# Reciprocal roots by eight small DVE operations a step, in place of POOL's powers

## What was changed

POOL's powers and their exponent tile go. `pin` now holds the variance times a constant (HALF, negative). DVE takes a first value from the bits of the number with one operation and refines it twice, with seven more operations on 18 columns, placed between its others through the step; the last writes `pout`. One semaphore, `rstd`, takes the place of two.

```
+HALF = -0.5 / 3.375 ** 2
+SEED = float(0x5f3759df - 2 ** 30 - 2 ** 22)
...
-            pexp = s1("pexp", [P, NPW])
+            ny, nw, nq, nz, nb, nv = (s1(f"newton_{k}", [P, NPW]) for k in range(6))
...
 POOL, head of the step:
-                    if n is not None and (n.i is not None or n.c >= 1):
-                        m = n + -1
-                        pool.wait_ge(var_ready, m.at(1, 1))
-                        for k, used in ((XN, xn_done), (XN2, xn2_done)):
-                            if tile_of(k - 2) is not None:
-                                pool.wait_ge(used, tile_of(k - 2).at(1, 1))
-                        heads = H if tile_of(PV - 1) is not None else 1
-                        for a, b, done in ((H, NPW, rstd), (0, heads, rstd_h)):
-                            nc.gpsimd.tensor_tensor(pout[:, m.slot(2), a:b], pin[:, m.slot(2), a:b], pexp[:, a:b],
-                                                    ALU.pow).then_inc(done, 1)
                     t = tile_of(YY)
                     if t is not None:
                         pool.wait_ge(rg_done, t.at(1, 1))
-                        pool.wait_ge(rstd_h, n.at(1))
+                        pool.wait_ge(rstd, n.at(1))
...
 DVE:
+                def inverse_root(tile_of, m, k):
+                    h, y0 = pin[:, m.slot(2), :], ny[:, :]
+                    if k == 0:
+                        dve.wait_ge(var_ready, m.at(1, 1))
+                        wait(dve, newton, m.at(7))
+                        vec.tensor_scalar(y0.bitcast(I32), h.bitcast(I32), -0.5, SEED, ALU.mult, ALU.add
+                                          ).then_inc(newton, 1)
+                        return
+                    dve.wait_ge(newton, m.at(7, k))
+                    if k == 1:
+                        vec.tensor_tensor(nq[:, :], y0, y0, ALU.mult).then_inc(newton, 1)
+                    elif k == 2:
+                        vec.tensor_tensor(nw[:, :], nq[:, :], h, ALU.mult).then_inc(newton, 1)
+                    elif k == 3:
+                        vec.scalar_tensor_tensor(out=nb[:, :], in0=nw[:, :], scalar=5.0 / 3.0, in1=nw[:, :],
+                                                 op0=ALU.add, op1=ALU.mult).then_inc(newton, 1)
+                    elif k == 4:
+                        vec.scalar_tensor_tensor(out=nz[:, :], in0=nb[:, :], scalar=1.25, in1=y0,
+                                                 op0=ALU.add, op1=ALU.mult).then_inc(newton, 1)
+                    elif k == 5:
+                        vec.tensor_tensor(nq[:, :], nz[:, :], nz[:, :], ALU.mult).then_inc(newton, 1)
+                    elif k == 6:
+                        vec.tensor_tensor(nv[:, :], nq[:, :], h, ALU.mult).then_inc(newton, 1)
+                    else:
+                        for off, used in ((XN, xn_done), (XN2, xn2_done), (YY, y_done)):
+                            if tile_of(off - 2) is not None:
+                                dve.wait_ge(used, tile_of(off - 2).at(1, 1))
+                        vec.scalar_tensor_tensor(out=pout[:, m.slot(2), :], in0=nv[:, :], scalar=2.0 / 3.0, in1=nz[:, :],
+                                                 op0=ALU.add, op1=ALU.mult).then_inc(rstd, 1)
...
 in DVE's step, each between the operations named:
   0: after pin (L728), before rk (L735)
   1: after seen (L738), before swp, S (L745 to L750, every other step)
   2: before the mask round 0 (L647)      3 and 4: behind it, before y (L759)
   5: after y (L759), before junk (L764)  6 and 7: after junk, before nm (L775), posi (L781), mask round 1
```

More of the change, by code:

```diff
@@ L249, in build @@
             var_ready = sem("var_ready")
-            rstd, rstd_h = sem("rstd"), sem("rstd_h")
+            newton, rstd = sem("newton"), sem("rstd")
             nm1, nm2 = sem("nm1"), sem("nm2")
@@ L377, in _ @@
             def _(pool):
-                nc.gpsimd.memset(pexp[:, :], -0.5).then_inc(prep_p, 1)
-                nc.gpsimd.memset(pin[:, :, :], 1.0).then_inc(prep_p, 1)
+                nc.gpsimd.memset(pin[:, :, :], -1.0).then_inc(prep_p, 1)
                 nc.gpsimd.memset(V[:, :, :, :, :], 0.0).then_inc(prep_p, 1)
@@ L457, in weights @@
                 def weights():
-                    act.wait_ge(prep_p, 3)
+                    act.wait_ge(prep_p, 2)
                     act.wait_ge(wa_in, 16)
@@ L630, in weights @@
                                              ).then_inc(prep_v, 1)
-                dve.wait_ge(prep_p, 2)
+                dve.wait_ge(prep_p, 1)
                 def row(a, t):
@@ L666, in step @@
                     if n is not None:
-                        wait(dve, rstd_h, n.at(1, -1))
+                        wait(dve, rstd, n.at(1, -1))
                     w = tile_of(ROT)
@@ L706, in step @@
                         dve.wait_ge(ss_done, p.at(1, 1))
-                        z = vec.tensor_scalar(pin[:, m.slot(2), 0:H], pin[:, m.slot(2), 0:H], 1.0 / HD, GN_EPS,
+                        z = vec.tensor_scalar(pin[:, m.slot(2), 0:H], pin[:, m.slot(2), 0:H], HALF / HD, HALF * GN_EPS,
                                               ALU.mult, ALU.add)
@@ L728, in step @@
                                     z = vec.tensor_scalar(pin[:, m.slot(2), H + 1 - k:H + 2 - k],
-                                                          mv[:, k, w_.slot(2), 1:2], LN_EPS, None, ALU.add)
+                                                          mv[:, k, w_.slot(2), 1:2], LN_EPS, HALF, ALU.add,
+                                                          ALU.mult)
                         z.then_inc(var_ready, 1)
+                        inverse_root(tile_of, m, 0)
                     if r is not None:
@@ L739, in step @@
                                           ).then_inc(seen_done, 1)
+                    if m is not None:
+                        inverse_root(tile_of, m, 1)
                     c = tile_of(SCORE)
@@ L750, in step @@
                         vec.tensor_tensor(S4[:, 1, :], Sm, S4[:, 0, :], ALU.subtract).then_inc(s4_done, 1)
+                    if m is not None:
+                        inverse_root(tile_of, m, 2)
                     if c is not None:
                         mask_round(c, 0)
+                    if m is not None:
+                        inverse_root(tile_of, m, 3)
+                        inverse_root(tile_of, m, 4)
                     t = tile_of(PV)
@@ L760, in step @@
                                           ).then_inc(rg_done, 1)
+                    if m is not None:
+                        inverse_root(tile_of, m, 5)
                     if r is not None:
@@ L768, in step @@
                                                      accum_out=pos2[:, r.slot(4), k:k + 1]).then_inc(pos_f, 1)
+                    if m is not None:
+                        inverse_root(tile_of, m, 6)
+                        inverse_root(tile_of, m, 7)
                     for k, (off, done, used) in enumerate(((XN, nm1, xn_done), (XN2, nm2, xn2_done))):
@@ L852, in _ @@
                 pe.wait_ge(consts_in, 2 * 16)
-                pe.wait_ge(prep_p, 3)
+                pe.wait_ge(prep_p, 2)
                 def slots_transposed(a, done):
```

## The computation

```
def _layernorm(x, axis=-1, eps=1e-05):
    m = jnp.mean(x, axis=axis, keepdims=True)
    v = jnp.var(x, axis=axis, keepdims=True)
    return (x - m) / jnp.sqrt(v + eps)
...
    def _L0_xattn_ref(query, key, value, ...):
        q, k, v = ...                               # 16 heads of 16
        q = _xpos(q, downscale=False)
        k = _xpos(k, downscale=True)
        sim = jnp.einsum('bhnd,bhsd->bhns', q, k) * _decay_mask(L, H)[None]
        ret = jnp.einsum('bhns,bhsd->bhnd', sim, v)
        mu = ret.mean(axis=-1, keepdims=True)
        var = ret.var(axis=-1, keepdims=True)
        ret = (ret - mu) / jnp.sqrt(var + GN_EPS)
        gate = jax.nn.silu(query @ g_w.T + g_b)
        return ret * gate @ out_w.T + out_b
...
    x = x + jnp.tanh(g_xattn[0]) * _L0_xattn_ref(_layernorm(x), ctx_1024, ctx_1024, ...)
    x = x + jnp.tanh(g_ffn[0]) * _L0_ffn_ref(_layernorm(x), ...)     # top 2 of 8 experts, and a shared one
```

## Where the time went without the edit

| | before |
|---|---|
| time, median of 3 runs | 760.73 us |
| the profiled execution's own time / its span | 760.76 / 758.7 us |
| granted TensorE clock, mean of the span | 0.971 |
| busy: PE, DVE, ACT, POOL | 638.4, 489.6, 473.4, 472.8 us |
| busy from 120 to 380 us: PE, DVE, ACT, POOL | 207.7, 242.0, 190.3, 244.8 us |
| POOL's powers (L395), in all | 124.2 us in 78 instructions |

### One profiled run, no edit

One profiled execution on the slowest core, in us unless ns is written; L12 is line 12 of the kernel. 1 busy time (PEld: TensorE's weight loads), 2 busy tenths in 40 slices (PEclk: granted clock), 3 DMA queues, 4 the chain that ended last, 5 costly groups with the idle time before them and its releaser, 6 DMA issues. The chain is left out here.

```text
span 758.7 us, 22735 instructions
## 1 busy us (share of the span) xinstructions
PE 638.4 (84%) x7189; PEld 501.1 (66%) x7190; DVE 489.6 (65%) x1574; ACT 473.4 (62%) x997; POOL 472.8 (62%) x375
## 2 busy tenths in 40 slices
PE   2678887788788778887692799999999999999995
PEld 1456665666666566665581699977777777777774
DVE  5578999999999999999674344443333333333331
ACT  4667877777777777776550244456666666666663
POOL 3478899999999999999983000024444444444444
PEclk9899999999999999999896799999999999999998
DMA  6111112221221222221111631235555555555553
GB/s 239 57 57 56 58 45 84 86 62 62 83 74 51 83 83 61 64 64 50 47 40 49 210 106 48 68 82 85 83 82 77 79 82 83 83 77 79 81 78 42
DMA packets 46022, 58.47 MB, mean 77 GB/s; under 512 B 6130, under 2 KB 38514, under 8 KB 45428
## 3 DMA queue, kind: packets, MB, share of 16 engines
q1 hardware_dynamic: 31668, 39.12, 17.4%
q0 software_dynamic: 14304, 18.69, 15.6%
HBM read 34.91 MB, written 26.83 MB: 81 GB/s over the span
## 5 line engine op out<-in xcount | busy, mean ns | idle before, releaser
L1165 POOL DMA_INDIRECT out<-yb,xg x78 | 121.4, 1557 | 219.4 <-ACT yb L1215 215.1
L1399 PE MATMUL yD<-WFH,hs 128*128 (+1 forms) x832 | 153.2, 273 | 0.2 <-DVE hs L1283 0.2
L395 POOL TENSOR_TENSOR pout<-pin,pexp 128x2 f32<-128x2 f32 x78 | 124.2, 1603 | 24.2 <-DVE pin L728 23.6
L1283 DVE TENSOR_TENSOR hs<-hT,hs 128x512 f16<-128x512 f32 x78 | 53.9, 691 | 109.7 <-ACT hs L1197 109.7
L1399 PE MATMUL yD<-WFL,hs 128*128 (+1 forms) x416 | 113.4, 273 | 0.0
L1373 PE MATMUL uA<-WFH,xgs 128*128 x312 | 105.5, 379 | 0.4 <-issue 0.4
L1399 PEld LDWEIGHTS yD<-WFH,hs 128*128 128x128 f16 x832 | 81.4, 98 | 8.9 <-issue 0.5
L1186 ACT ACTIVATE g<-uA 128x512 f32<-128x512 f32 x78 | 46.6, 597 | 58.1 <-PE uA L1373 58.1
L445 POOL DMA_INDIRECT rows_by_expert<-xn,posi x64 | 65.6, 1025 | 17.3 <-issue 11.8
L647 DVE TENSOR_TENSOR sim<-bS,c 128x512 f32<-128x512 f32 x96 | 63.0, 684 | 10.4 <-PE bR L986 9.8
L1278 DVE TENSOR_TENSOR xgs<-xg_t,xgs 128x256 f16<-128x256 f32 x78 | 33.1, 424 | 46.8 <-ACT xgs L1177 46.4
(11 more groups left out here) (179 smaller groups left out, 1704.8 us busy)
## 6 DMA issues: line engine op xcount, KB each, us to landing
xg<-rows_by_expert SPq DMA_DIRECT2D x78, 129.0 KB, 2.9
stage<-wf_in SPq DMA_DIRECT2D x36, 256.0 KB
X<-x_in SPq DMA_DIRECT2D x32, 128.0 KB, 3.0
ctxb<-ctx_in SPq DMA_DIRECT2D x32, 128.0 KB
out<-X SPq DMA_DIRECT2D x32, 128.0 KB, 1.7
rows_by_expert<-pad_in SPq DMA_DIRECT2D x16, 129.0 KB, 3.5
rows_by_expert<-pad_in SPq DMA_DIRECT2D x1, 1806.0 KB, 7.9
out<-yb,xg POOLq DMA_INDIRECT x78, 3.9
```

The costliest lines, as they stand in the source:

```text
L395: nc.gpsimd.tensor_tensor(pout[:, m.slot(2), a:b], pin[:, m.slot(2), a:b], pexp[:, a:b], ALU.pow).then_inc(done, 1)
L1165: pool.indirect_dma_start(out_d[:, :], bass.IndirectOffsetOnAxis(ap=xg[:, j % RX, TK:TK + 1].bitcast(I32), axis=0), yb[:, j % RY, :], None ...
L1283: vec.tensor_tensor(flat(hs[:, p.slot(2), 1]), hidden(p, kind), flat(hs[:, p.slot(2), 0]), ALU.subtract).then_inc(h_lo, 1)
L1399: z = mm(yD[p.slot(2)][:, :], st, mo, start=k == 0 and q_ == 0, stop=k == FC - 1 and q_ == 2)
```

## Expected

POOL and DVE both full; relieved, POOL no longer bounds. DVE's 9.9 us plus 0.9 to 1.2 for new operations plus 0.2 to 0.5 collision make 11.0 to 11.6 us a step: +6 us, 767 us, 752 to 781 (8 in 10).

## On the chip

Change in run time: +10.2%.

| | before | after |
|---|---|---|
| time, median | 760.96 us | 838.82 us (837.39 to 839.42, 4 runs) |
| ratio, 95% interval | | 1.1019 (1.1000 to 1.1038) |
| profiled execution's own time / span | 760.76 / 758.7 us | 839.42 / 837.3 us |
| granted TensorE clock, mean | 0.971 | 0.915 |
| first instruction of the second part (PE `cnt`) | 419.7 us | 498.7 us |

The kernel became 10% slower. The second part takes 339 us in both (758.7 - 419.7 and 837.3 - 498.7), so the whole loss of 79 us is in the first.

What follows compares the result with a forecast made beforehand.

Steps and rivals of the forecast that it cites:

- DVE is as full as POOL and gives nothing up: First part, 120 to 380 us: DVE busy 242, POOL 245 of 260 us; DVE really needs about 9.9 of 11.1 us.
- The eight cost 0.9 to 1.2 us a step: Eight small DVE operations: independent ones about 0.08 us, those directly behind their input nearer 0.2, on the path.
- the 26 steps called packed: First part: about 0.25 us more in each of some 26 packed steps, plus less in the others: +6 us.
- The collision between POOL and DVE: POOL's SBUF work lengthening L697 and L704, 0.85 us a step lost; 0.2 to 0.5 us was to stay or move.
- The two tiny operations: DVE's L697 (664 ns, one element) and L704 (491 ns), claimed long only because POOL works on SBUF; 0.15 us each unhindered.
- the right victim: L794 on DVE, named with posi as where part of the collision might move; 0.2 to 0.5 us in all.
- DVE's waits for PE, 0.4 us a step, would be filled: DVE's slack: 0.2 us a step waiting for PE at L647, as much again before smaller groups.
- A step of 11.0 to 11.6 us, 767 us in all, 752 to 781: First part's step about 0.25 us longer, +6 us in all; range held 8 times in 10.
- The direction: Whole kernel: chances faster 0.35, the same 0.09, slower 0.56.
- The other side: POOL ahead, collisions and PE waits vanish, new operations hide at 0.1 us each: step 10.75, about 751 us; faster 0.35.
- The part after 420 us is untouched: Second part of the kernel, after 420 us: no change expected.

## Afterwards

### Why the prediction missed

The kernel went from 761 to 838.8 us. The main cause of these 78 us has two halves, each measured by a kernel of its own, and both fall on DVE, which bounded the first part before and after.

- The eight operations hold DVE for 1.2 us a step. Put on top of the kernel before, with their result unused, they made it 38.7 us longer.
- POOL, relieved of its powers, runs its SBUF operations at the moment when DVE subtracts for `q` (two operations of 128x512 a step, both inputs in SBUF), and holds it up. With only two of the eight operations left, the changed kernel still lost 37.9 us. With only a wait that keeps POOL off its `sim` multiply until `q` is done, the whole change came down from 838.8 to 798.6 us.

With both (two operations, and the wait) it stood at 768.2 us.

The prediction's steps:

- **DVE is as full as POOL and gives nothing up; it needs 9.9 of 11.1 us.** Nothing speaks against it, and no run shows a gain from freeing POOL: with two added operations and without the `q` collision the kernel took 768.2 us, above the 761 of before.
- **The eight cost 0.9 to 1.2 us a step.** Right at the upper end. From the starts in one step: about 0.23 us for the first behind its input, 0.1 and 0.09 for the next two, 0.31 for the pair behind the mask round (1.51 in place of 1.20 us from mask to `y`), 0.09, and 0.42 for the last two: 1.24 us. Two long operations of 0.60 us each in their place, on the kernel before, cost nearly the same (37.2 us). But 1.2 us times the 26 steps called packed is 31 us, and 38.7 came, as much as 1.2 us in 32 steps would make.
- **The collision between POOL and DVE "shrinks, but part of it stays, or moves to posi and L794: 0.2 to 0.5 us" a step** (L794 is DVE's subtraction for `q`). This step failed. The collision was 0.85 us before, and the forecast let it fall. The two tiny operations that POOL held up before did give back 0.8 us (664 to 149 ns and 491 to 201 ns), but `q` lost 2 x 532 ns = 1.06 us and `nm` (two operations of one element that read the root) 2 x 231 ns = 0.46 us a step. The collisions grew to about 1.5 us. The prediction named the right victim and then did not follow POOL's new order through the step: its `y` multiply starts 0.05 us after `nm`, and its `sim` multiply is released by ACT 0.4 us after `q` has begun.
- **DVE's waits for PE, 0.4 us a step, would be filled.** The old ones mostly were (at the mask multiply 3.8 us in 200 before, 0.3 after). But new idle time came that the sum has no term for: 1.40 to 1.54 us at the head of four of the five passes of the loop, with nobody to wait for, and 5.5 us in 200 of waiting for PE in front of `rk`.
- **A step of 11.0 to 11.6 us, 767 us in all, 752 to 781.** It came to 13.65 and 838.8 us. Of the 2.6 us a step, 1.24 is operations, 0.7 collisions (1.5 new less 0.8 given back), 0.35 the idle time at the head of a pass (1.40 / 4), and 0.4 the waits in front of `rk` (1.5 us in four steps). As about as much waiting for PE went away elsewhere (1.5 us in four steps before), some 0.3 us a step isn't placed. The direction was given only a chance of 0.56; two prices on the engine that has no slack, and no gain on any path, bore more.
- **The other side: POOL comes ahead and both old collisions vanish.** They did, nearly (149 and 201 ns are left of the two operations), and the kernel became slower all the same, for POOL now met `nm` and `q`.
- **The part after 420 us is untouched.** Right, 339 us in both.

The lower clock (0.88 in place of 0.99 from 120 to 380 us) is no main cause. The two long operations lost 37 us with a granted clock of 1.00 in this stretch, the eight unused ones 39 us at 0.98, and the kernel with the collision and two operations took 1.0 us a step more than the kernel before where both ran at 1.00. It does lengthen the full change by some us: all seven waits in front of `rk` from 160 to 360 us (5.5 us) stand behind a stretch in which the clock was down (0.50 to 0.69), and over the whole first part these waits grew from 1.4 to 11.8 us. With `sim` made to wait for `q` they were 1.4 us again. That PE's own waiting for `q` (26.2 us in 200, 2.1 before) brings the clock down fits, but no run isolates it.

### What to carry to other kernels

Move work only to an engine that has time: here it went from a POOL whose powers no run shows to have set the pace onto a DVE that was idle for 2.0 us in 44. Before an operation on POOL goes away, look at what DVE does beside it and what POOL will do there instead: a long instruction that hinders nobody may be what keeps two engines out of each other's way. A held-up instruction shows as busy, so compare means of the same line between traces, and match its end with the end of the other engine's instruction.

### What was not expected of the hardware

- POOL's powers (2.9 us on 128x16) hindered no DVE operation beside them, in the kernel before: `nm`, with two SBUF inputs, took 151 ns an operation wholly beside them, and `q` kept its 681 ns with its first half beside them. POOL's multiply of 128x512 held a DVE subtraction until the multiply was over (1.28 us a pair without it, 2.35 with it), and DVE held POOL's `WFL` in turn (1.16 to 1.60 us).
- DVE lost 1.4 to 1.7 us each time the loop of four steps came round, four times, in all four kernels with eight added operations (1886 DVE instructions, 41 to 42 packets of the q14 instruction queue), and never in those with two (1648 and 1652) or none (1574; 20 to 21 packets). It looks like the loading of a loop body that has grown too long, but no run isolates it.
- A DVE held up by POOL reached back to DVE by way of the clock: in the kernel with the collision and two operations DVE waited for PE in front of `rk` in four of 16 steps, 0.76 to 1.56 us each, always behind a clock of 0.69, and in none of the twelve at 1.00.
